# The last attention step in two halves of 256 queries, and its tail on VectorE alone

## The diff under test

The last step is taken out of the common loop and done in two halves of 256 queries. A score bank then holds two heads of one half of the rows, the matmuls alternate between the halves, and one exp covers both heads. Score matmuls of the other key tiles without maxima alternate between the halves too (`head`). While the second half of the last step runs, the first half is copied, normalized and projected, through the `mx` banks. Behind the last step VectorE does all the elementwise work of the last chunk, reading gate and up from PSUM; of the second half of the chunk before, it takes over the gating and the rounding from GpSimd. TensorE does the last chunk's first gate and up products ahead of the FFN output of the chunk before.

```diff
+        def head(i, kt, idx):
+            return ORDER[idx] if 8 * i + kt + LEAD < TK else idx
...
+            def half_scores(h, kt):
+                g = NG - 1
+                if h == 0 and kt == 0:
+                    pe.wait_ge(s_sh[g], 64 * NCH)
+                for v in range(2):
+                    for a in range(2):
+                        rows = slice(HALF * a, HALF * a + SROWS)
+                        ps = free(("half", h, kt, a)) if v == 0 else bank(("half", h, kt, a))
+                        last = nc.tensor.matmul(ps[:, v * HQ:(v + 1) * HQ], kop[rows, 2 * g + v, kt * P:(kt + 1) * P].bitcast(F32R),
+                                                qop[rows, 2 * g + v, h * HQ:(h + 1) * HQ].bitcast(F32R), start=True, stop=True)
+                        if v == 1:
+                            last.then_inc(s_full, 1)
+            def half_weighted(h, kt):
+                pe.wait_ge(s_emp, RN[("half", h, kt, 1)] + 1)
+                if kt == 0 and h == 0:
+                    pe.wait_ge(s_osb, STEPS - 1)
+                elif kt == 0:
+                    pe.wait_ge(e_osb, 1)
+                cols = slice(h * HQ, (h + 1) * HQ)
+                for r in range(NR):
+                    last = times(o_ps[32 * r:32 * r + VW, cols], vst[:, LAST // 2 % 2, kt, NR * (NG - 1) + r, :], prob[:, kt % 2, r, cols],
+                                 start=(kt == 0), stop=(kt == KT - 1))
+                last.then_inc(s_pv, 1)
+            def half_turn(h):
+                ps = mxfree(("N", STEPS - 1, h))
+                pe.wait_ge((e_osb, e_osb1)[h], 1)
+                for q in range(2):
+                    last = turn(ps[:, q * P:(q + 1) * P], osb[:, (2 * h + q) * P:(2 * h + q + 1) * P])
+                last.then_inc(s_mxf, 1)
+            def half_a_turn(h):
+                ps = mxfree(("T1", LAST, 0)) if h == 0 else free(("T1", LAST, 1))
+                pe.wait_ge(s_norm, STEPS - 1)
+                pe.wait_ge(s_mxe, MN[("N", STEPS - 1, h)] + 1)
+                for q in range(2):
+                    last = turn(ps[:, q * P:(q + 1) * P], attn[:, 2 * h + q, :])
+                last.then_inc(s_mxf if h == 0 else s_full, 1)
+            def half_out(h):
+                ps = mxfree(("O", LAST, h))
+                if h == 0:
+                    pe.wait_ge(s_mxe, MN[("T1", LAST, 0)] + 1)
+                else:
+                    pe.wait_ge(s_emp, RN[("T1", LAST, 1)] + 1)
+                for q in range(2):
+                    last = times(ps[:, q * P:(q + 1) * P], attnT[:, (2 * h + q) * P:(2 * h + q + 1) * P], wog[:, LAST // 2, :])
+                last.then_inc(s_mxf, 1)
...
+            def gate_up(t):
+                ps = mxfree(("G", LAST, t))
+                pe.wait_ge(s_emp, RN[("T2", LAST, t // 2)] + 1)
+                for n, w in enumerate((wgT, wuT)):
+                    last = times(ps[:, n * 512:n * 512 + FF], xqT[:, t * P:(t + 1) * P], w[:, :])
+                last.then_inc(s_mxf, 1)
...
+            for h in range(2):
+                for kt in range(KT):
+                    half_scores(h, kt)
+                    if kt > 0:
+                        half_weighted(h, kt - 1)
+                    elif h == 1:
+                        half_weighted(0, KT - 1)
+                    else:
+                        weighted(STEPS - 2, KT - 1)
+                    for at in range(2):
+                        if h == 0 and misc(STEPS - 1, kt, at):
+                            others(misc(STEPS - 1, kt, at))
+                    if h == 1 and kt == 1:
+                        half_turn(0)
+                    if h == 1 and kt == 3:
+                        half_a_turn(0)
+                    if h == 1 and kt == 5:
+                        half_out(0)
+            half_weighted(1, KT - 1)
+            half_turn(1)
+            half_a_turn(1)
+            half_out(1)
+            x_turn(("T2", LAST, 0), e_xq, 1, range(2))
+            gate_up(0)
+            gate_up(1)
             for m in range(FT):
                 h_turn(LAST - 1, m)
+            x_turn(("T2", LAST, 1), e_xq, 2, range(2, 4))
             down(LAST - 1)
+            gate_up(2)
+            gate_up(3)
             for h in range(2):
-                x_turn(("T2", LAST, h), (e_xq, s_xq)[h], (1, LAST + 1)[h], range(2 * h, 2 * h + 2))
-            for t in range(QT):
-                widen("gate", wgT, LAST, t, ("T2", LAST, t // 2))
-                widen("up", wuT, LAST, t, ("T2", LAST, t // 2))
-            for h in range(2):
-                if h == 0:
-                    pe.wait_ge(e_hq, 1)
-                else:
-                    pe.wait_ge(s_hq, QT * LAST + 2)
+                pe.wait_ge(e_hq, h + 2)
...
-            o_out(STEPS - 1)
-            n_out(STEPS - 1)
-            flat(("T1", LAST), attnT[:, :])
-            flat(("O", LAST), a0[:, :, :].rearrange("p t d -> p (t d)"), (s_x1, LAST))
+            for h in range(2):
+                for kt in range(KT):
+                    for a in range(2):
+                        ps = full(("half", h, kt, a))
+                        if a == 0:
+                            act.wait_ge(s_pv, 8 * (STEPS - 1 + h) + kt - 1)
+                        nc.scalar.activation(prob[:, kt % 2, a:NR:2, h * HQ:(h + 1) * HQ], ps[:, :].rearrange("p (v t) -> p v t", v=2),
+                                             ACT.Exp, scale=SCALE).then_inc(s_emp, 1)
+                    if h == 0 and kt == 0:
+                        o_out(STEPS - 2)
+                    for at in range(2):
+                        if h == 0 and misc(STEPS - 1, kt, at):
+                            others(misc(STEPS - 1, kt, at))
+            act.wait_ge(s_pv, 8 * (STEPS + 1))
+            put(osb[:, HQ:CH], o_ps[:, HQ:CH]).then_inc(e_osb1, 1)
+            put(attnT[:, HQ:CH], full(("T1", LAST, 1))[:, 0:HQ]).then_inc(s_emp, 1)
+            def x_out(h):
+                put(xqT[:, h * HQ:(h + 1) * HQ], full(("T2", LAST, h))[:, h * HQ:(h + 1) * HQ]).then_inc(s_emp, 1)
+            def tanh_of(t):
+                act.wait_ge(s_mxf, MN[("G", LAST, t)] + 1)
+                if t == 0:
+                    act.wait_ge(s_hq, QT * (LAST - 1) + 2)
+                    act.wait_ge(e_hq, 1)
+                nc.scalar.activation(th[:, t, :], mxbank(("G", LAST, t))[:, 0:FF], ACT.Tanh, scale=0.5).then_inc(e_th, 1)
+            x_out(0)
+            tanh_of(0)
+            tanh_of(1)
             for m in range(FT):
                 h_out(LAST - 1, m)
+            x_out(1)
             y_out(LAST - 1)
-            for h in range(2):
-                ps = full(("T2", LAST, h))
-                put(xqT[:, h * 2 * P:(h + 1) * 2 * P], ps[:, h * 2 * P:(h + 1) * 2 * P]).then_inc(s_emp, 1)
-            act.wait_ge(s_hq, QT * LAST)
-            for t in range(QT):
-                gate_out(LAST, t)
-                put(uc[:, t, :], full(("up", LAST, t))[:, 0:FF], scale=0.5).then_inc(s_emp, 1)
+            tanh_of(2)
+            tanh_of(3)
...
-                    gated(f, 2, QT * f + 3)
+                    if f < LAST - 1:
+                        gated(f, 2, QT * f + 3)
                     h_step(0, QT * f + 1)
                     h_rounded(0, QT * f + 1, QT * f + 1, RN[("hT", f - 1, FT - 1)] + 1 if f > 0 else 0)
-                    gated(f, 3, QT * f + 4)
+                    if f < LAST - 1:
+                        gated(f, 3, QT * f + 4)
                     normed(NG * c + 2)
                     h_step(1, QT * f + 2)
                     h_rounded(1, QT * f + 2, QT * f + 2, 0)
-                    for t in (2, 3):
+                    for t in (2, 3) if f < LAST - 1 else ():
                         h_scaled(t, 2 * f + 2)
-                    for t in (2, 3):
+                    for t in (2, 3) if f < LAST - 1 else ():
                         h_step(t, QT * f + t + 1)
                         h_rounded(t, QT * f + t + 1, QT * f + t + 1, 0)
-            f, n = LAST, LAST + 1
-            half = slice(2, 4)
-            cols, blks = slice(2 * P, 4 * P), slice(2 * XB, 4 * XB)
-            resid(f)
-            normed(STEPS - 1)
             for h in range(2):
                 tiles = slice(2 * h, 2 * h + 2)
                 pool.wait_ge(s_ave, LAST + 1 + h)
                 tt(ars[:, tiles], ave[:, tiles], negpow[:, tiles], ALU.pow).then_inc(s_ars, 1)
             final(LAST - 1)
-            pool.wait_ge(e_an, QT)
-            tt(t1[:, half, :], t2[:, half, :], cb_tab[:, f // 2, :].unsqueeze(1).to_broadcast([P, 2, P]), ALU.mult).then_inc(s_ah, 1)
...
+            def h_half(f, h, k):
+                el, bl = slice(2 * h * FF, (2 * h + 2) * FF), slice(2 * h * FB, (2 * h + 2) * FB)
+                h_scales(bl, QT * f + 2 * h + 2, 2 * f + h + 1)
...
+                v.tensor_tensor(hqa[:, el].rearrange(BLK, k=16), hh[:, el].rearrange(BLK, k=16),
+                                hinv[:, bl].unsqueeze(2).to_broadcast([P, 2 * FB, 16]), ALU.mult).then_inc(e_hq0, 1)
...
```

(192 more changed lines are left out.)

40 lines of the change are left out of this document (29 added, 11 removed).

## The computation

```python
mod = (silu(c) @ wmod).reshape(4, 6, 1, 128)          # sa, ca, ga, sb, cb, gb
ga, gb = (sign(g) * max(|g|, 0.25) for g in (ga, gb))
h = layernorm(x) * (1 + ca) + sa
q, k, v = split(h @ Wq.T), split(h @ Wk.T + bk), split(h @ Wv.T)   # 16 heads of 8
x = x + ga * (softmax(q @ k.T / sqrt(8)) @ v @ Wo.T + bo)
h = layernorm(x) * (1 + cb) + sb
# fp4(t): blocks of 16; scale = max|t| / 6; t / scale rounded to 0, .5, 1, 1.5, 2, 3, 4, 6
gate, up = fp4(h) @ fp4(w_gate).T, fp4(h) @ fp4(w_up).T            # 352 wide
x = x + gb * (fp4(silu(gate) * up) @ fp4(w_down).T)
```

## The kernel as it stood

| | us |
|---|---|
| median of three runs | 923.27 |
| the profiled execution's own time | 923.75 |
| its span | 922.0 |
| TensorE busy | 835.7 (91%) |
| VectorE busy | 739.5 (80%) |
| ScalarE busy | 665.2 (72%) |
| GpSimd busy | 410.2 (44%) |
| 866.5 to 922.0: TensorE, VectorE, ScalarE, GpSimd busy | 25.98, 26.30, 11.87, 21.39 |

### Its profile

One profiled execution on the slowest core, in us unless ns is written; L12 is line 12 of the kernel. 1 busy time (PEld: TensorE's weight loads), 2 busy tenths in 40 slices (PEclk: granted clock), 3 DMA queues, 4 the chain that ended last, 5 costly groups with the idle time before them and its releaser, 6 DMA issues.

```text
span 922.0 us, 13955 instructions
## 1 busy us (share of the span) xinstructions
PE 835.7 (91%) x4954; PEld 336.7 (37%) x4954; DVE 739.5 (80%) x985; ACT 665.2 (72%) x1321; POOL 410.2 (44%) x424
## 2 busy tenths in 40 slices
PE   5599899999999999999999999999999999999743
PEld 3243233333333433343333433343333433343333
DVE  6497998898898789888998789878989798872154
ACT  6017778878877787878887788778877787878520
POOL 2001152235665348343754457253833465337644
PEclk9559999999999999999999999999999999999875
DMA  3900300041113000310113000310110000000000
GB/s 119 277 13 2 115 25 20 18 127 47 36 48 105 24 25 25 115 40 21 48 47 104 13 24 25 127 36 25 46 28 11 12 25 25 1 2 24 1 12 12
DMA packets 33229, 42.54 MB, mean 46 GB/s; under 512 B 3908, under 2 KB 18696, under 8 KB 33160
## 3 DMA queue, kind: packets, MB, share of 16 engines
q1 hardware_dynamic: 33160, 41.65, 15.5%
HBM read 22.24 MB, written 18.87 MB: 45 GB/s over the span
## 4 chain that ended last, share of the span: by engine, by line
PE 73%; DVE 16%; ACT 6%; issue 2%; POOL 1%; DMA 1%; SPq 0%; POOLq 0%; ACTq 0%
PE ring L494 28%; PE o_ps L401 24%; PE ring L401 11%; DVE nm L1132 10%; PE ring L398 6%; ACT prob L804 5%; PE mx L457 4%; ACT osb L657 1%; DMA kparts<-prob 1%; DVE gc L1237 1%; DVE hsc L1229 1%; DMA kop<-kparts 0%; DVE hmax L1224 0%; DVE qop L1075 0%; DVE hinv L1232 0%
## 5 line engine op out<-in xcount | busy, mean ns | idle before, releaser
L1132 DVE TENSOR_REDUCE nm<-mx 128x1 f32<-128x1024 f32 x512 | 613.4, 1215 | 113.7 <-PE mx L457 108.5
L804 ACT ACTIVATE prob<-ring 128x512 f32<-128x512 f32 x1024 | 546.6, 603 | 117.9 <-PE ring L494 113.4
L457 PE MATMUL mx<-kop,qop 62*128 62x512 f32 x1024 | 396.7, 466 | 17.9 <-DMA kop<-kparts 8.8
L494 PE MATMUL ring<-qop,kop 64*128 64x512 f32 x1024 | 385.2, 451 | 16.6 <-ACT prob L804 14.4
L401 PE MATMUL o_ps<-prob,vst 128*9 128x512 f32 x2048 | 268.6, 596 | 12.0 <-ACT osb L657 10.1
L494 PEld LDWEIGHTS ring<-qop,kop 64*128 64x128 f32 x1024 | 168.2, 185 | 289.9 <-ACT prob L804 243.5
L457 PEld LDWEIGHTS mx<-kop,qop 62*128 62x128 f32 x1024 | 170.6, 191 | 52.7 <-DVE nm L1132 36.3
L401 PEld LDWEIGHTS o_ps<-prob,vst 128*9 128x9 f32 x2048 | 31.3, 88 | 87.8 <-ACT prob L804 51.5
L946 POOL TENSOR_TENSOR attn<-nsb,rden 128x128 f32<-128x128 f32 x32 | 13.0, 407 | 110.7 <-DVE rden L1147 110.7
L959 POOL TENSOR_SCALAR tg<-gc 128x352 f32<-128x352 f32 x28 | 38.8, 1387 | 20.6 <-DVE gc L1237 20.6
L953 POOL TENSOR_TENSOR th<-hh,hinv 128x352 f32<-128x352 f32 x30 | 22.9, 786 | 41.0 <-DVE hinv L1232 41.0
(11 more groups left out here) (165 smaller groups left out, 727.1 us busy)
## 6 DMA issues: line engine op xcount, KB each, us to landing
qop<-qparts SPq DMA_DIRECT2D x64, 128.0 KB, 3.7
kop<-kparts SPq DMA_DIRECT2D x32, 256.0 KB, 3.9
kparts<-parts SPq DMA_DIRECT2D x14, 512.0 KB, 3.8
qparts<-parts SPq DMA_DIRECT2D x14, 512.0 KB, 4.8
xin<-in_L_attn_x SPq DMA_DIRECT2D x8, 256.0 KB, 3.6
qop<-shift SPq DMA_DIRECT2D x128, 4.0 KB
xres<-in_L_attn_x SPq DMA_DIRECT2D x8, 256.0 KB, 2.9
out<-res SPq DMA_DIRECT2D x7, 256.0 KB, 2.6
```

The costliest lines, as they stand in the source:

```text
L457: last = nc.tensor.matmul(mxbank(("mx", u))[:, half * 512:(half + 1) * 512], qop[rows, 2 * g + v, q * P:(q + 1) * P].bitcast(F32R), kop[ro ...
L494: nc.tensor.matmul(free(("st", i, kt, idx))[:, :], kop[at:at + SROWS, 2 * g + r // 2, kt * P:(kt + 1) * P].bitcast(F32R), qop[at:at + SROW ...
L804: nc.scalar.activation(prob[:, kt % 2, ORDER[idx], :], ps[:, :], ACT.Exp, scale=SCALE).then_inc(s_emp, 1)
L1132: v.tensor_reduce(nm[:, j % 2, col:col + 1], mxbank(("mx", u))[:, :], AX_X, ALU.max, negate=True).then_inc(s_mxe, 1)
```

## A guess before measuring

ScalarE was to pace the last step, VectorE alone the tail: last PV's end 864.5 + tail 37.7 = 902 us of span, plus 1.75 in the time itself, 904 us; range 899 to 911.

## On the chip

Faster: a run takes 1.0% less time than it did.

The changed kernel took 913.25 us (median; 911.97 to 915.46) against 923.36 us for the kernel before beside it: a ratio of 0.9895, 95% interval 0.9874 to 0.9916. It is faster by about 10 us, but 9 us above the forecast and outside its range. The profiled execution took 911.97 us, the fastest of its four runs, with a span of 910.2 us.

The account below looks back on a forecast made before the run.

Parts of the forecast that it names:

- the direction: Whole kernel: faster by over 0.2% at chance 0.95, within at 0.01, slower at 0.04.
- the tail: From the last PV's end to the span's end: the bigger piece, 37.7 us after the change, 55.5 before.
- The last three pieces: End of the tail: last transposes, product and sum as now, 1.54 + 0.57 + 2.92 + 0.43 us.
- the end of the last PV: End of the last step, called T0: moves from 866.5 to about 864.5 us.
- the pace of the half blocks: Last step: ScalarE's two exps per half block, 1.2 us, set the pace, as PE needs less.
- its slower case: Leftover h work on VectorE delays the first o_ps copy, PE serialises each half block, GpSimd slows VectorE: about 926 us.
- a second term of the sum that gave 864.5: Four key tiles before the last step: neighbouring score matmuls in one half save about 1 us.
- 1 to 1.5: Last step: 0.5 to 1 us saved in the step, 0.5 from the last, shorter PV.
- VectorE's list in the tail: VectorE working alone from the last PV's end, second norm to the two h quantizations: about 30 us.
- the way to the first gate: VectorE's list behind the first quantization: residual and statistics 1.5 us, wait for the first gate about 2.
- The two quantizations: VectorE's list in the tail: first and second quantization, 3.1 us each.
- the bookkeeping of h: VectorE's list in the tail: two h quantizations of about 5.4 us, 10.8 together.

## Afterwards

### Why the prediction was wrong in size and right in direction

**The main cause of the gain: the last chunk reaches its first gating much earlier.** The kernel went from 923.36 to 913.25 us. Behind the last PV (the product with V) the first gating (VectorE's first operation on the gate and up products) came after 25.3 us before (891.88 - 866.54) and after 9.4 us with the change (878.98 - 869.53). Behind the first gating nothing was won: 30.1 us before, 31.2 after. With the last step put back whole and the new tail kept, the kernel took 916.43 us and the first gating came 16.6 us behind the last PV. So of the 15.9 us, 8.7 come from the first half's shorter path through VectorE and the new order, and 7.2 from its head start: the first half is normalized, projected and modulated while the second half's scores still run.

The path that the new tail shortened, in the timeline of the kernel before (start us, length us, engine, line, operation; in brackets what the engine waited for):

```profile
878.82 0.42 DVE L1204 TENSOR_REDUCE amax<-h 128x16 f32<-128x256 f32 x1
...
882.90 0.42 DVE L1204 TENSOR_REDUCE amax<-h 128x16 f32<-128x256 f32 x1 [2.63 <-POOL h L1052]
...
885.70 0.43 DVE L1353 TENSOR_TENSOR xq<-xqa,asc 128x256 f32<-128x256 f32 x1
...
889.10 0.66 PE L398 MATMUL ring<-ident,xq 128*128 128x128 f32 x2 [2.17 <-POOL xq L1062]
...
891.88 0.53 DVE L1358 SCALAR_TENSOR_TENSOR tg<-th,gc 128x352 f32<-128x352 f32 x1 [5.23 <-ACT gc L657]
```

VectorE began to quantize the first half 12.3 us behind the last PV, 8.6 with the step whole and the new tail. It needed 7.3 us (878.82 to 886.13) instead of 3.4, as it waited 2.63 us in between for GpSimd's modulation of the second half and then took that half's maximum and scales. From there to the first gating it was 5.75 us instead of 4.6: the transposes of both halves stood ahead of the first gate products in TensorE's list, which waited for GpSimd again (2.17 us). These three make the 8.7. How they divide between the single edits was tried for two alone: in the kernel before, moving GpSimd's sum for the chunk before the last behind the second half's quantization brought the first gating 2.5 us forward, and in the changed kernel, putting that chunk's FFN output back ahead of the last chunk's gates cost 1.9 us up to the first gating and 1.0 us of tail.

**The forecast of the direction and of the tail held in kind.** It named the tail as the bigger piece, gave it 37.7 us, and it took 40.7. The last three pieces (transposes, wait, product) came out at 1.54 + 0.57 + 2.91 us, as before.

**The step that failed: the end of the last PV.** It was put at about 864.5 us; it was 869.5, later than before the change (866.5). The forecast took ScalarE as the pace of the half blocks, and it was, at 1.11 us each, until 855.85 us. Then ScalarE stood still for 5.18 us: TensorE's next PV block could not start before VectorE had copied the first half of `o_ps`, and that copy stood in VectorE's list behind a gating of 352 columns and a quantization of 704, taken over from GpSimd, which began only at 848 us behind the normalization of the step before, and behind one sum of the residual. The copy started at 858.04. With only that copy given to ScalarE the kernel took 907.9 us and the last PV ended at 865.65: 3.9 us of the 5.0 missing here. This is the mechanism that the prediction named for its slower case, at about 926 us with every half block serialised; it happened once, not sixteen times.

Most of the other 1.1 us is a second term of the sum that gave 864.5. Alternating the scores in the four key tiles ahead of the last step was put at about 1 us, and the traces show next to nothing of it: from the PV block ahead of these tiles to the last one of the step before it took 15.60 us (826.66 to 842.26) where it had taken 15.64 (827.03 to 842.67), and 15.60 again with the copy on ScalarE. The pair of scores behind a PV block fell from 0.73 us to between 0.50 and 0.57, and the next pair rose to as much as 0.95. From the start of that last block to the end of the last PV, the kernel with the copy on ScalarE gained 0.9 us (23.87 to 23.01) where 1 to 1.5 was forecast; ScalarE's copy (0.39) and its waits behind the transposes and the projection put between half blocks (0.62, 0.78, 0.70) lie in that stretch.

**The second miss: VectorE's list in the tail, 33 us instead of 30.** The groups by shape of VectorE, 869.5 to 903 us, in the changed kernel:

```profile
L1355 DVE TENSOR_TENSOR hq<-th,hsc 128x704 f32<-128x704 f32 x2 | 2.7, 1367 | 0.1
...
L1372 DVE SCALAR_TENSOR_TENSOR tg<-th,mx 128x352 f32<-128x352 f32 x4 | 2.1, 514 | 3.1 <-ACT th L929 3.1
L1347 DVE TENSOR_TENSOR uc<-th,tg 128x704 f32<-128x704 f32 x2 | 1.8, 893 | 0.1
...
L1343 DVE TENSOR_SCALAR gc<-th 128x704 uint32<-128x704 uint32 x2 | 1.1, 526 | 0.2
```

The single operations are as forecast: 0.89 us for a product of 704 columns and 0.53 for the operation with a scalar, estimated at 0.55. What was sized too low is the way to the first gate, from the end of the first quantization to the first gating: 4.6 us (874.40 to 878.98) where 1.5 us of residual work and 2 us of waiting were put. Its four products run at a granted clock of 0.50 and take 2.70 us. Then one of the two last products of h, the gated product (L1355), took 1.84 us instead of 0.89, beside GpSimd's last sum: 0.9 us. The two quantizations (3.41 us each, 3.1 forecast) and the bookkeeping of h (5.66 without that loss, 5.4 forecast) make up the rest.

### What to carry to other kernels

When an engine's work is split so that another engine can start early, look at the first thing that the split itself waits for, and at what stands ahead of it in that engine's list: a copy of 0.42 us queued behind 10 us of unrelated work cost 4 us, and giving it to ScalarE, the engine that had stood still for it, got them back at 0.39 us of ScalarE's time. A forecast that adds up an engine's list behind a point should do the same for the list ahead of that point, with the time at which its first item can start. Work moved off the critical path still meets its neighbours: place the last sums of a slow engine where the fast one waits anyway. With the FFN output of the chunk before put back ahead of the last chunk's gates, GpSimd's last sum fell into a wait of VectorE, and all of VectorE's products of 704 columns behind it kept their 0.89 us.

### What the runs showed of the hardware beyond what was expected

**These VectorE and GpSimd operations shut each other out for whole instructions.** The timeline of the changed kernel (start us, length us, engine, line, operation):

```profile
890.96 0.89 DVE L1349 TENSOR_TENSOR th<-uc,tg 128x704 f32<-128x704 f32 x1
891.14 1.83 POOL L999 TENSOR_TENSOR res<-y,x 128x512 f32<-128x512 f32 x1 [14.50 <-ACT y L751]
...
891.88 1.84 DVE L1355 TENSOR_TENSOR hq<-th,hsc 128x704 f32<-128x704 f32 x1
```

GpSimd's sum, which takes 1.26 us in the kernel with the FFN output of the chunk before put back ahead of the last chunk's gates, when VectorE waits, is issued during a VectorE product and takes 1.83 us; the next VectorE product, issued while that sum still runs, takes 1.84 us instead of 0.89. The one that had begun is not slowed. With the last step whole, VectorE's product came first, kept its 0.89 us, and only GpSimd's sum took 1.83. The Trainium skill, page "SBUF — State Buffer", section "SBUF: two separate sides", says that the port pair shared by the two engines is an exclusive lock, which a GpSimd operation or a VectorE operation with two inputs in SBUF, whichever starts first, gets for the whole instruction. The trace agrees, with 1.84 us beside 0.89 for a product with two such inputs.

**The granted clock paid part of a delay back.** Busy time of each engine by stretch (window and its length in us; PE, PEld, DVE, ACT, POOL busy; then the granted clock), of the changed kernel:

```profile
848.00:856.00 8.00, 6.76 (x74) 2.97 (x72) 7.62 (x13) 7.57 (x14) 5.25 (x5) 1.00 0.01 2
856.00:861.00 5.00, 2.39 (x18) 1.02 (x22) 2.86 (x6) 0.00 (x0) 0.00 (x0) 0.75 0.00 0
...
869.50:874.50 5.00, 1.95 (x8) 1.26 (x8) 4.27 (x15) 0.77 (x2) 0.00 (x0) 0.77 0.00 2
874.50:879.00 4.50, 3.90 (x8) 2.31 (x9) 1.25 (x7) 0.85 (x2) 0.70 (x1) 0.50 0.00 0
```

The same of the kernel with the FFN output of the chunk before ahead of the last chunk's gates:

```profile
870.80:879.20 8.40, 5.78 (x46) 5.10 (x46) 5.50 (x20) 2.35 (x6) 0.69 (x1) 1.00 0.00 1
879.70:882.20 2.50, 2.00 (x7) 1.39 (x8) 0.04 (x1) 0.82 (x3) 1.26 (x1) 1.00 0.04 13
```

In the changed kernel TensorE was busy for 1.95 of the 5 us ahead of the first gate products, and they ran at 0.50, the 1.2 GHz level: 2.70 us. With that FFN output ahead of them it had been busy for 5.78 of 8.4 us, the clock was 1.00, the 2.4 GHz level, and the same four products took 1.44 us. The Trainium skill, page "TensorE: Matmul & The Clock Gate", section "What's actually happening", names these two levels and says that activity releases the throttle; both rows agree. In the stall around 858 us the clock fell as well (0.75 between 856 and 861), and the first PV block behind it took 1.04 us instead of 0.55.
